# The last tile of the scan's input: from GpSimd to ScalarE for odd states

## The edit

ScalarE makes the last tile (`QT - 1`) for every state, at the same place of its program where it made it for even states: in the step of group 2 of the state before, behind that step's decay. GpSimd's `make_uT` and its semaphore go away. TensorE waits for one count of ScalarE's tiles instead of one count of each engine. Constants, buffers and the order of everything else stay.

```diff
-def by_scalar(n):
-
-    return QT * (n + 1) - by_pool(n)
-
-
-def by_pool(n):
-    return (n + 1) // 2
...
-            def make_uT(n):
-
-                c = n // NST
-                if n % NST == 1:
-                    wait_emptied(pool, "dxT", c, QT - 1)
-                    wait_emptied(pool, "xpT", c)
-                least(pool, u_done, DG * (n - 1))
-                pool.tensor_tensor(uT[:, n % 2, QT - 1, :], dxT[c % 2][:, QT - 1, :],
-                                   bcT[:, c % 2, QT - 1, 2 + n % NST:3 + n % NST].to_broadcast([P, DI]),
-                                   ALU.mult).then_inc(uT_pool, 1)
...
                 for k in range(STEPS):
                     n = NST * c + k // DG
-                    if k % DG == 0 and n % 2 == 0:
-                        make_uT(n + 1)
                     if k % 2:
                         make_ch(STEPS * c + k - 1)
...
                         make_uT(n + 1, 1)
                     if n + 1 < NST * NSEC and k % DG == 1:
                         make_uT(n + 1, 2)
-                    if n + 1 < NST * NSEC and k % DG == 2 and n % 2:
+                    if n + 1 < NST * NSEC and k % DG == 2:
                         make_uT(n + 1, QT - 1)
...
                 least(pe, scans, k - 1)
                 if g == 0:
-                    pe.wait_ge(uT_act, by_scalar(n))
-                    least(pe, uT_pool, by_pool(n))
+                    pe.wait_ge(uT_act, QT * (n + 1))
                 for i in range(QT):
```

More of the change, by code:

```diff
@@ L258, in build @@
         uT_act = sem("uT_act")
-        uT_pool = sem("uT_pool")
         u_done = sem("u_done")
```

## What the kernel has to compute

```python
xp = jnp.einsum('bli,pi->blp', x, x_proj_w)
delta = jax.nn.softplus(xp[..., :1] * dt_w[:, 0] + dt_b)
Bp = xp[..., 1:DS + 1]
Cp = xp[..., DS + 1:]
A = -jnp.exp(A_log)
dA = jnp.exp(delta[..., None] * A)
dB = delta[..., None] * Bp[:, :, None, :] * x[..., None]

def step(h, inp):
    dA_t, dB_t, C_t = inp
    h = dA_t * h + dB_t
    return (h, jnp.einsum('bdn,bn->bd', h, C_t))
```

## Baseline

| | |
|---|---|
| time, median of 3 runs | 1444.78 us (1442.53 to 1445.28) |
| the profiled execution's own time | 1446.95 us |
| its span in the profile | 1445.2 us |
| TensorE busy with matmuls | 1253.3 us (87%) |
| ScalarE busy | 929.3 us (64%) |
| GpSimd busy | 870.9 us (60%) |
| VectorE busy | 845.1 us (58%) |
| first and last transpose of the scan's input | 89.2 us and 1061.1 us |
| ScalarE's tiles of the scan's input | 448, median 0.71 us |
| GpSimd's tiles of the scan's input | 64, median 1.04 us |

### Profiler output for the unedited kernel

One profiled execution on the slowest core, in us unless ns is written; L12 is line 12 of the kernel. 1 busy time (PEld: TensorE's weight loads), 2 busy tenths in 40 slices (PEclk: granted clock), 3 DMA queues, 4 the chain that ended last, 5 costly groups with the idle time before them and its releaser, 6 DMA issues. The chain is left out here.

```text
span 1445.2 us, 19478 instructions
## 1 busy us (share of the span) xinstructions
PE 1253.3 (87%) x7072; PEld 942.8 (65%) x7072; DVE 845.1 (58%) x1193; ACT 929.3 (64%) x1574; POOL 870.9 (60%) x554
## 2 busy tenths in 40 slices
PE   2879889899999998999998899889772999999991
PEld 1257567577656766766675676678662777777770
DVE  1157678678777778777777877879651111111114
ACT  2488878888988887897889788878821111111114
POOL 1058587677788779778877977988862122222223
PEclk9899799989999999998999999999885999999996
DMA  8100120102112111211211120141302033233317
GB/s 223 59 30 30 33 72 31 45 30 74 45 50 84 45 38 45 73 45 43 78 44 36 40 74 30 37 133 34 106 9 84 10 95 85 84 95 94 84 19 244
DMA packets 60228, 94.32 MB, mean 65 GB/s; under 512 B 8322, under 2 KB 46999, under 8 KB 60004
## 3 DMA queue, kind: packets, MB, share of 16 engines
q1 hardware_dynamic: 49860, 78.60, 16.8%
q0 software_dynamic: 10272, 14.47, 4.9%
HBM read 70.98 MB, written 27.63 MB: 68 GB/s over the span
## 5 line engine op out<-in xcount | busy, mean ns | idle before, releaser
L516 POOL TENSOR_TENSOR ch<-h,c_bc 128x1024 f32<-128x1024 f32 x256 | 610.2, 2385 | 200.5 <-DVE h L1193 185.5
L1193 DVE TENSOR_TENSOR_SCAN h<-decay,carry,banks 128x512 f32<-128x512 f32 x384 | 484.0, 1271 | 129.6 <-PE banks L911 98.2
L911 PEld LDWEIGHTS banks<-ident,uT 128*128 128x128 f32 x2048 | 250.2, 146 | 255.6 <-issue 167.1
L628 ACT ACTIVATE decay<-delta,nega 128x512 f32<-128x512 f32 x512 | 364.0, 715 | 57.8 <-DVE h L1193 56.3
L911 PE MATMUL banks<-ident,uT 128*128 128x128 f32 x2048 | 327.6, 284 | 62.0 <-DVE h L1193 40.5
L922 PE MATMUL banks<-ident,ch 128*128 128x128 f32 x2048 | 318.4, 281 | 9.5 <-POOL ch L516 5.8
L922 PEld LDWEIGHTS banks<-ident,ch 128*128 128x128 f32 x2048 | 250.8, 146 | 12.3 <-POOL ch L516 6.9
L888 ACT ACTIVATE hid<-banks,b_sb 128x640 f32<-128x640 f32 x64 | 50.8, 794 | 245.3 <-PE banks L1167 245.3
L609 POOL DMA_INDIRECT y_rows<-eo_w,gidx x40 | 61.9, 1547 | 241.3 <-DVE eo_w L1444 236.0
L1193 DVE TENSOR_TENSOR_SCAN h<-decay,banks 128x512 f32<-128x512 f32 x128 | 154.2, 1212 | 62.9 <-PE banks L911 48.2
L638 ACT ACTIVATE uT<-dxT_odd,bcT 128x512 f32<-128x512 f32 x224 | 153.2, 712 | 0.2
(11 more groups left out here) (141 smaller groups left out, 1384.3 us busy)
## 6 DMA issues: line engine op xcount, KB each, us to landing
c_bc<-c_rows SPq DMA_DIRECT2D x64, 512.0 KB, 3.7
w_even<-in_w_dram SPq DMA_DIRECT2D x8, 1024.0 KB, 8.7
w_odd<-in_w_dram SPq DMA_DIRECT2D x8, 1024.0 KB, 8.0
slot_rows<-rows POOLq DMA_DIRECT2D x1, 5160.0 KB
xg<-slot_rows SPq DMA_DIRECT2D x8, 645.0 KB, 4.3
x_in<-in_x_dram SPq DMA_DIRECT2D x8, 512.0 KB, 6.5
xb<-in_x_dram SPq DMA_DIRECT2D x8, 512.0 KB, 7.4
y_rows<-rows SPq DMA_DIRECT2D x8, 512.0 KB, 6.3
```

The lines of the kernel that those rows point to most:

```text
L516: pool.tensor_tensor(ch[:, j % RC, :, :], h[:, k % RH:k % RH + 2, :], c_bc[:, q % RB, n % 2:n % 2 + 1, :].to_broadcast([P, 2, SEC]), ALU.m ...
L628: act.activation(decay[:, k % RD, :], delta[:, c % 2, g, :], ACT.Exp, scale=nega[:, n % NST, g:g + 1]).then_inc(decay_done, 1)
L911: mm = pe.transpose(u_ps[k % 2][:, tcol(i)], uT[:, n % 2, i, g * P:(g + 1) * P], ident[:, :])
L1193: dve.tensor_tensor_scan(h[:, k % RH, :], decay[:, k % RD, :], u_ps[k % 2], start, ALU.mult, ALU.add).then_inc(scans, 1)
```

## A guess before measuring

The prediction took TensorE to bound the scan where the change acts (busy 114.5 of 122 us). Its terms, 8.5 + 3 + 2 - 5 = 8.5 us slower, gave 1453 us, with a range from 1442 to 1463 us.

## On the chip

The edit cost 1.2% of the run time.

The kernel with the change takes 1461.46 us (median of 4 runs, 1460.62 to 1462.14) against 1445.03 us for the kernel before beside it: a ratio of 1.0116, 95% interval 1.0099 to 1.0134, about 16.4 us slower. The profiled execution took 1461.11 us, with a span of 1459.3 us.

What follows compares the result with a forecast made beforehand.

Steps and rivals of the forecast that it cites:

- ordinary steps do not notice the move: Ordinary scan steps: ScalarE has room for one more 0.71 us copy per eight steps; GpSimd drops a 1.03 us multiply.
- the transposes behind the burst start 1.2 us later in seven sections, 8.5 us: Behind the two SiLU passes, TensorE waits for ScalarE's tile behind another decay: 7 x 1.2 = 8.5 us lost.
- I allow 3 us: Transposes behind the burst's idle time: a longer idle time may slow them to half pace in more sections, 3 us.
- 2 us for the copies while ScalarE makes delta: Where ScalarE makes delta: its extra copies add perhaps 2 us.
- 5 us back from GpSimd's waits: TensorE's waits for GpSimd, 5.8 us for products with C and one of 4.0 us: perhaps half returns, 5 us.
- The way to the other side, TensorE catching up after the burst: After the burst: the later tile costs nothing and all GpSimd waits go, 1444.8 - 9.8 = 1435 us; chance of faster 0.18.

## Afterwards

### Why the prediction had the direction but half the size

The forecast was 1453 us, 8.5 us slower; it came out 16.4 us slower, at 1461.46 us.

The main cause is one tile of a section: the last tile of the scan's input for state 9, which ScalarE now makes behind the burst of two SiLU passes and two table loads, behind two decays. Moving this tile alone took the kernel before from 1442.6 to 1454.8 us; giving it alone back to GpSimd took the kernel after to 1446.2 us. It costs in two ways of about the same size: a later start of TensorE's transposes, and a TensorE clock of 1.2 instead of 2.4 GHz for longer behind the longer idle time. In the two profiled executions the span grew by 14.1 us: TensorE was busy 7.0 us longer with the same 7072 matmuls (1260.3 against 1253.3 us) and idle 7.1 us longer.

- **That ordinary steps do not notice the move: borne out in the main.** ScalarE's load was not the main cost. With the two tiles made ahead of the two decays at that one step of a section, and every tile still ScalarE's, the kernel took 1448.4 us. Had each moved tile cost its share, giving one in eight back would have saved 2 us and not some 13. About 3 us of loss (0.22%, interval 0.06 to 0.38%) remain with the other seven tiles; what they cost is not shown.
- **That the transposes behind the burst start 1.2 us later in seven sections, 8.5 us: the delay was borne out, its price less evenly.** TensorE's idle time there rose from 3.10 to 4.35 us in the fifth section and by 1.25 to 1.28 us in all seven. But in the first two sections, where the wait was 4.6 and 4.9 us already and the transposes behind it ran at half pace before too, nothing was lost by the third burst; the mean clock in between was higher after the change (0.95 and 0.98 against 0.93 and 0.94). From the third burst to the seventh each section lost 3.5 us.
- **"I allow 3 us" for the slower pace behind the idle time: the step that failed.** The term was named and its size was wrong: it measured 7 to 11 us. In five sections the 8 us behind the burst ran at a mean clock of 0.62 to 0.69 after the change, while before two of the five ran at 1.00, two at 0.79 and one at 0.66. The 7.0 us by which the same matmuls took longer are one measure of it. The runs with transposes give another: when transposes of the identity kept TensorE busy through this wait, the kernel after took 1442.7 us and the kernel before 1436.9 us. By their ratios to the kernel before, the change costs 0.38% with the clock held behind the burst, about 5.5 us (some 3 us either way), and 1.16% without. That would leave about 11 us to the clock. But of these two kernels the one without the change had the lower clock over the whole run (0.945 against 0.950, 14 us more at 1.2 GHz, worth some 4 us by the price of 0.3 us worked out below); by this estimate the change costs some 9.5 us at an equal clock and the low clock some 7, not 3.
- **2 us for the copies while ScalarE makes delta, and 5 us back from GpSimd's waits: small, and not separated.** TensorE's wait for the products with C fell from 5.8 to 4.6 us. The single wait of 4.0 us for GpSimd's tile went away, but it lay in the last section, where TensorE's waits of over 2 us ahead of these transposes add up to 9.4 us before and 8.7 us after, so little of it returned. The sum without the clock term was 8.5 + 2 - 5 = 5.5 us; the runs with transposes give 5.5 to 9.5 us and the profiled executions 7.1 us more idle time. That the parts agree one by one is not shown.
- **The way to the other side, TensorE catching up after the burst: it did not, from the third burst on.** With transposes in both kernels and no low clock in either, the sixth section stayed 1.9 us longer (125.0 against 123.1 us).

How the rows could have told: the profile before had the 3.1 us wait in five sections, with 0.63 us for the four transposes behind it in three of them and 1.09 us in another. A wait that only sometimes brings the low clock suggests that a longer one can turn the others; the sections' clocks, not the one section's row, were to be read. At about 0.3 us for each microsecond at 1.2 GHz (the fifth section before has 12.7 us of it and is 3.7 us longer than the same section at the full clock in the kernel before with transposes), the 27 us more at the low clock after the change (198 against 171 us) would be some 8 us.

The Trainium skill, "TensorE: Matmul & The Clock Gate", section "HAM oscillation — how this bites in real kernels", tells of a kernel in which waits between groups of matmuls drop TensorE's clock again and again, and puts the cost at half of the time at the low clock. The trace agrees that a low clock follows such waits: behind each of the five waits of 4.35 us the next 8 us ran at 0.62 to 0.69. It differs on the price: half of 12.7 us is 6.4 us, and the section was 3.7 us longer. That TensorE does not bound every step of the section would explain this; it was not tested.

What stays open: the split between the clock (7 to 11 us) and the later start (5.5 to 9.5 us) is not sharp, since low clocks also occur elsewhere in the scan and differ from kernel to kernel. With the tiles of states 9, 11 and 13 given back the kernel took 1452.2 us, more than with state 9 alone, and why its clocks fell so was not tried.

### What to carry to other kernels

A tile that moves to an engine with room on average is paid for at the one place where that engine is already the last to arrive: find the longest idle time of the bounding engine, see which tile ends it, and keep new work out from in front of that tile, or put the tile ahead of work that is not due yet. Where TensorE is the bound, price a longer wait with the clock behind it as well as with the wait; a look at the granted clock behind the same wait in every section shows whether there is clock left to lose. Work that needs no new data, put into the wait, tells the two apart, as far as the clock elsewhere stays the same: compare the mean clocks of the runs before you trust the difference.

### What the runs showed of the hardware that was not expected

- More work made the kernel faster: 20 useless transposes in each of seven waits took the kernel before from 1442.6 to 1436.9 us, 0.43%.
- The clock behind one and the same wait is not settled by its length. Behind 3.08 to 3.10 us of idle time the next 8 us ran at 0.66, 0.79 or 1.00 in the kernel before and at 0.60 to 0.81 in a kernel with the same wait and three tiles of eight odd states still on GpSimd. That kernel took 1442.5 us in one run with a mean clock of 0.944 and 1450.8 to 1453.1 us in the nine with 0.934 to 0.936.
